# Masks as the stationary operand: 130 moving weight columns instead of 512 moving mask columns in a graph attention layer

## The chip, the cores and the metric

One NeuronCore of a Trainium2 chip runs the whole program. The metric is the device time in microseconds (us). Engines are named as in the profile: PE is the matrix engine (PEld its load of the stationary operand), DVE the vector engine, ACT the scalar engine, POOL the GpSimd engine, SP the engine that issues the transfers.

## The reference, cut to what matters

```
h   = layernorm(x, ln1)                       # x: 8192 x 512
Wh  = h @ W                                   # 8192 x 64
e   = leaky_relu(f_src[:, None] + f_dst[None, :], 0.2)
att = softmax(where(adj > 0, e, -9e15), axis=1)   # adj: 8192 x 8192, int32
x   = x + (att @ Wh) @ fc_w.T + fc_b
m   = gelu(layernorm(x, ln2) @ fc1_w.T + fc1_b) @ fc2_w.T + fc2_b   # hidden 1024
out = x + m
```

A row of the adjacency without a neighbour gets the mean of Wh, since all its scores are equal. `exp(leaky_relu(s + d))` falls apart into two products: where s + d is at least 0 it is `exp(s) * exp(d)`, otherwise `exp(0.2 s) * exp(0.2 d)`. So the kernel needs, for each of the two cases, a 0/1 mask (neighbour and case), and the attention is two matrix products of masks with weights that hold the factor of the column, followed by a factor for each row.

## The kernel before, in words

A prelude computes layer norm 1, Wh, and the two sets of weights `wpos` and `wneg` (each Wh times the column's factor, split into a high and a low part, fp32r, 64 + 64 columns). Then the 8192 rows are done in 16 blocks of 512 (`ib`), and in each block the 8192 neighbours come in 32 steps `q` of two tiles of 128 neighbours. In one step:

- SP loads 512 KB of adjacency (ring `adj_ring`, 4 deep).
- DVE makes the sign of s + d for the two tiles (`sign`, line 702, two instructions) and multiplies it with adj > 0 (`mask_sign`, line 714), in `sign_ring`, 2 deep.
- ACT turns the result into two masks, `mpos` (line 522) and `mneg` (line 523), each 128 neighbours x 1024 (two tiles x 512 rows), fp32r, in a ring of `RM` = 2 steps.
- PE (`attention`, lines 895 to 903) does for each tile one matmul of 512 mask columns against the 128 stationary columns of `wpos[:, j]`, one against `wneg[:, j]`, and for the step four matmuls of 512 columns with 3 stationary columns each, which sum the denominators (`den_pos`, `den_neg`, bf16 in three parts); those four stand side by side in the array.

The MLP runs beside the attention. Each block is cut in two halves of 256 rows; while block `ib` does its attention, the halves of blocks before it go through `fc`, layer norm 2, `fc1` (line 949: 8 hidden tiles, 12 matmuls of 256 columns each), gelu on ACT and `fc2` (line 965: 8 hidden tiles, 6 matmuls of 512 columns each). Tables of numbers at the top (`FC1_AT`, `GELU_AT`, `SPLIT_AT`, `FC2_AT`, `FC_AT`, ...) say at which step of a half each engine does its part. Every engine takes its instructions in the order in which they are written.

Between two blocks stands the epilogue. DVE multiplies the two attention results out of PSUM with rows of factors that were broadcast over the partitions by DMA (`a_bc`, `c_bc`, line 726 and 727), does the same for the denominators (730, 731), then frees the PSUM banks for PE's next block. PE sums the denominators with matmuls against ones (lines 914 and 919, fp32), DVE adds the mean of Wh for rows without neighbours (747, 750), and PE's `fc` (line 927, fp32, four per block) multiplies with `fcw2`. POOL adds fc's bias to x (line 435).

The blocks 2 to 15 are passed in a hardware loop, two blocks in one iteration.

Of the kernel before, what the change touches and what calls it, by code (L numbers as in the profile page):

```python
# [7 lines left out]
ALU = mybir.AluOpType  # L8
# [7 lines left out]
P = 128  # L16
# [3 lines left out]
FE = F + 2  # L20
HID = 2 * D
# [11 lines left out]
RM = 2  # L33
# [7 lines left out]
EPI_CHAIN = 6  # L41
# [19 lines left out]
BIAS_AT = 6  # L61
# [11 lines left out]
FCB_AT = 30  # L73


def gat_layer(nc, x, adj_tiles, w, w_t, a, fc_wt, fc_b, ln1_g, ln1_b, ln2_g, ln2_b,
# [9 lines left out]
    with ctx:  # L86
# [16 lines left out]
        wpos = sb("wpos", [P, NT, 2 * F], F32R)  # L103
        wneg = sb("wneg", [P, NT, 2 * F], F32R)
# [11 lines left out]
        fcw2 = sb("fcw2", [P, D], F32)  # L116
        ident = sb("ident", [P, P], F32)
        ones = sb("ones", [P, P], F32)
        negd = sb("negd", [P, NT], F32)
        den_pos = sb("den_pos", [P, NT, 3], BF16)  # L120
        den_neg = sb("den_neg", [P, NT, 3], BF16)
        mean_wh = sb("mean_wh", [P, 1], F32)
# [24 lines left out]
        sact = part(24, 2)[0:NT, 0:3 * P].rearrange("p (c n) -> p c n", c=3)  # L147

        adj_ring = part(0, 16).bitcast(I32).rearrange("p (r n) -> p r n", r=RA)
        sign_ring = part(16, 4).bitcast(BF16).rearrange("p (r n) -> p r n", r=RM)  # L150
        s_bc = part(20, 4).rearrange("p (r n) -> p r n", r=2)
        a_bc = part(24, 2)
        c_bc = part(26, 2)
        comb = part(28, 2)
        x2 = [part(30 + 4 * i, 4).rearrange("p (t n) -> p t n", t=TS) for i in range(2)]
        xn = part(38, 2)
        tmp = xn
        gl = part(40, 2).rearrange("p (r n) -> p r n", r=2)
        fcb_bc = part(42, 2)
        row3 = c_bc[0:3, :]  # L160
        tail3 = part(24, 1).bitcast(BF16)[0:3, :]
        bias3 = part(44, 1).bitcast(BF16)
        ones3 = part(45, 1).bitcast(BF16)[:, 0:P]
# [12 lines left out]
        ac = small[:, 2:4, :]  # L176
        cols = small[:, 5:9, :]
        bd = small[:, 9:11, :]
# [6 lines left out]
        sac_dram = nc.dram_tensor("sac_dram", (3, N), F32, kind="Internal").ap()  # L185
# [5 lines left out]
        ps_wa, ps_misc = banks[6:8]  # L191
        ps_dt, ps_dmax, _, ps_s = ps_t
        ps_pos, ps_neg, ps_den, ps_x = banks[0:4]
# [13 lines left out]
        fcb_in = sem("fcb_in")  # L207
        carrier = sem("carrier")
        consts_set = sem("consts_set")
        prep_chain = sem("prep_chain")  # L210
# [21 lines left out]
        ac_ps = sem("ac_ps")  # L232
        sact_sb = sem("sact_sb")
        sac_out = sem("sac_out")
# [8 lines left out]
        ac_in = sem("ac_in")  # L243
        ac_free = sem("ac_free")
# [5 lines left out]
        attn_ps_free = sem("attn_ps_free")  # L250
        epi_chain = sem("epi_chain")
        den_parts = sem("den_parts")
        den_sum = sem("den_sum")
        den_read = sem("den_read")
        comb_made = sem("comb_made")
        comb_free = sem("comb_free")
        x_in = [sem("x_in0"), sem("x_in1")]
        xb_made = sem("xb_made")
        bias_chain = sem("bias_chain")
        bias3_made = sem("bias3_made")  # L260
        den_col = sem("den_col")
        den_col_read = sem("den_col_read")
# [39 lines left out]
        def _(sp):  # L302
            sp.dma_start(xin[0], x[0]).then_inc(xin_in[0], 16)
            for dst, src in ((ident[:, :], ident_in),
# [4 lines left out]
                             (fcw2[0:F, :], fc_wt), (fcw2[F:P, :], fc_wt)):  # L309
# [19 lines left out]
            sp.wait_ge(sact_sb, 1)  # L329
            sp.dma_start(sac_dram[0].rearrange("(t p) -> t p", p=P), sact[:, 0, :]).then_inc(sac_out, 16)  # L330
            sp.wait_ge(sac_out, 16)
            sp.dma_start(s_bc[:, 0, :], sac_dram[0:1, 0:BLK].broadcast_to([P, BLK])).then_inc(s_in[0], 16)
            sp.wait_ge(sact_sb, 3)
            for c in range(1, 3):
                sp.dma_start(sac_dram[c].rearrange("(t p) -> t p", p=P), sact[:, c, :]).then_inc(sac_out, 16)

            def block_sp(ib, par, attn, steps):
                first = isinstance(ib, int) and ib == 0
                for q in range(NQ):
# [13 lines left out]
                    if first and q == ROW3_AT:  # L353
                        sp.wait_ge(sac_out, 48)
                        sp.dma_start(row3, fc2_b.broadcast_to([3, D])).then_inc(row3_in, 16)
                    if first and q == FCB_AT:
                        sp.wait_ge(stage2_read, 2)
                        sp.dma_start(fcb_bc, fc_b.broadcast_to([P, D])).then_inc(fcb_in, 16)
                    if attn and q == 3 * NQ // 4:
                        if first:  # L360
                            sp.wait_ge(bias3_made, 1)
                        sp.wait_ge(ac_free, ib + 1)
                        for k, dst in ((1, a_bc), (2, c_bc)):
                            sp.dma_start(dst, sac_dram[k:k + 1, bass.ds(ib * BLK, BLK)]
                                         .broadcast_to([P, BLK])).then_inc(ac_in, 16)
                        sp.wait_ge(s_free, ib + 1)

                        nxt = (ib + 1) % NB
                        sp.dma_start(s_bc[:, 1 - par, :], sac_dram[0:1, bass.ds(nxt * BLK, BLK)]
                                     .broadcast_to([P, BLK])).then_inc(s_in[1 - par], 16)  # L370
# [8 lines left out]
                    if c == LOAD_AT and front:  # L379
                        if has_store(ib, half):  # L380
# [17 lines left out]
        def _(pool):  # L398
            pool.memset(warm[:, :], 0.0).then_inc(consts_set, 1)
            pool.memset(ones[:, :], 1.0).then_inc(consts_set, 1)  # L400
            pool.memset(minus_half[:, :], -0.5).then_inc(consts_set, 1)
            pool.wait_ge(consts_set, 4)
# [20 lines left out]
            def block_pool(ib, par, attn, steps):  # L423
                for half in range(NS):
                    back, front = steps[half]
                    n = 2 * ib - 3 + half
                    odd = half % 2
                    for c in range(HALF):
                        if front and c == BIAS_AT:

                            if isinstance(ib, int) and ib == 1:
                                pool.wait_ge(fcb_in, 16)
                            pool.wait_ge(x_in[odd], ib * 16)
                            for t in range(TS):
                                pool.tensor_tensor(x2[odd][:, t, :], x2[odd][:, t, :], fcb_bc, ALU.add  # L435
                                                   ).then_inc(xb_made, 1)
# [16 lines left out]
        def _(act):  # L453

            act.sem_inc(masks, 2 * RM)
# [578 lines left out]
```

## Time and profile before

| | |
|---|---|
| median of 2 runs | 1906.8 us (1902.84 to 1910.76) |
| profiled execution | span 1900.1 us from first to last instruction; its own device time was not kept, so the span stands for it, 6.7 us under the median |
| PE busy | 1770.1 us, 93% |
| DVE busy | 1608.9 us, 85% |
| ACT busy | 1305.2 us, 69% |
| POOL busy | 460.2 us, 24% |
| DMA | 339.02 MB, mean 178 GB/s |

The ends of matmuls in the profile are modelled, so one matmul's duration overlaps its successor's. What a matmul costs in a stream is read from the distance between two starts. "PEclk" is the granted clock of PE, 1.00 being 2.4 GHz and 0.50 being 1.2 GHz.

### The profile page before, as it was taken

Reading aid. Unit: us, or ns where it says so; the run is one execution under the profiler, and the core shown is the slowest. Engines: PE = TensorE matmul, PEld = TensorE weight load, DVE = VectorE, ACT = ScalarE, POOL = GpSimd, SP = SyncE. Lnnn points to the kernel's source line nnn. Section 1 sums busy time; section 2 is a strip of 40 time slices with the busy share of each in tenths; the row PEclk is TensorE's granted clock in tenths of the full one; section 3 lists DMA queues with packets and bytes.
Section 4 is the critical chain, followed back from the end, with each engine's and each line's share of the span. In section 5 each row is a group of like instructions: output and inputs, shape, how many; then the busy total and the mean of one; then the engine's idle time right before and its main releaser. Section 6 shows DMA issues by size and latency. Waiting matters only on the chain.

```text
span 1900.1 us, 32717 instructions
## 1 busy us (share of the span) xinstructions
PE 1770.1 (93%) x10286; PEld 1253.2 (66%) x10286; DVE 1608.9 (85%) x2404; ACT 1305.2 (69%) x1733; POOL 460.2 (24%) x414
## 2 busy tenths in 40 slices
PE   6978779999989998999999998999989998999998
PEld 6865336666666666766666666666666666666677
DVE  7869898989888998889888998889888988889831
ACT  4546567777767777777767776777767776777732
POOL 1120112222212222222222222222212122222222
PEclk9976689999999999999999999999999999999999
DMA  5515656565655555565556555565646555465510
GB/s 210 201 36 205 216 192 200 184 206 178 206 173 188 181 192 185 172 204 188 206 171 206 173 185 176 181 206 178 210 163 216 174 194 170 169 205 186 185 46 22
DMA packets 96151, 339.02 MB, mean 178 GB/s; under 512 B 11747, under 2 KB 12067, under 8 KB 93926
## 3 DMA queue, kind: packets, MB, share of 16 engines
q1 hardware_dynamic: 95974, 336.82, 52.8%
q8 instruction: 92, 1.51, 0.3%
q14 instruction: 85, 0.70, 0.1%
HBM read 319.90 MB, written 16.88 MB: 177 GB/s over the span
## 4 chain that ended last, share of the span: by engine, by line
issue 62%; POOL 15%; PE 14%; DVE 5%; ACT 2%; DMA 1%; POOLq 0%; SPq 0%; ACTq 0%; DVEq 0%; PEldq 0%
POOL m_lo L445 9%; POOL arena L435 5%; PE bank L848 3%; PE bank L949 3%; PE bank L965 3%; DVE arena L714 1%; PE bank L895 1%; DVE arena L702 1%; PE bank L834 1%; PE bank L896 1%; PE bank L903 1%; DMA arena<-in_adj_tiles 1%; DMA arena<-in_fc_wt 1%; ACT mneg L523 0%; ACT mpos L522 0%
## 5 line engine op out<-in xcount | busy, mean ns | idle before, releaser
L522 ACT ACTIVATE mpos<-arena 128x1024 fp32r<-128x1024 bf16 x512 | 542.3, 1059 | 297.1 <-PE bank L903 152.9
L714 DVE SCALAR_TENSOR_TENSOR arena<-arena 128x1024 bf16<-128x1024 int32 x512 | 674.1, 1317 | 29.6 <-DVE arena L750 4.5
L702 DVE TENSOR_SCALAR arena<-arena,negd 128x512 bf16<-128x512 f32 x1024 | 532.5, 562 | 105.5 <-ACT mneg L523 90.8
L523 ACT ACTIVATE mneg<-arena 128x1024 fp32r<-128x1024 bf16 x512 | 535.6, 1046 | 0.0
L895 PE MATMUL bank<-mpos,wpos 128*128 128x512 f32 x1024 | 458.6, 448 | 53.4 <-ACT mneg L523 28.7
L445 POOL TENSOR_TENSOR m_lo<-arena,m_hi 128x256 fp32r<-128x256 f32 x256 | 215.0, 844 | 927.0 <-ACT m_hi L532 927.0
L896 PE MATMUL bank<-mneg,wneg 128*128 128x512 f32 x1024 | 415.4, 406 | 0.0
L895 PEld LDWEIGHTS bank<-mpos,wpos 128*128 128x128 f32 x1024 | 199.5, 195 | 144.1 <-ACT mneg L523 39.9
L530 ACT ACTIVATE arena<-bank,fc_bias 128x256 f32<-128x256 f32 x256 | 118.7, 464 | 189.1 <-PE bank L949 165.2
L965 PE MATMUL bank<-fc_hi,m_hi 128*128 128x512 f32 x512 | 229.2, 448 | 11.6 <-POOL m_lo L445 10.1
L896 PEld LDWEIGHTS bank<-mneg,wneg 128*128 128x128 f32 x1024 | 200.7, 196 | 43.7 <-issue 14.4
L949 PE MATMUL bank<-h_hi,fc_hi 128*128 128x256 f32 x1024 | 180.5, 300 | 31.5 <-issue 26.9
L903 PE MATMUL bank<-mneg,den_neg 128*3 128x512 bf16 x1024 | 204.5, 396 | 0.0
L903 PE MATMUL bank<-mpos,den_pos 128*3 128x512 bf16 x1024 | 204.4, 396 | 0.0
L965 PE MATMUL bank<-fc_lo,m_hi 128*128 128x512 f32 x512 | 202.0, 394 | 0.0
L965 PE MATMUL bank<-fc_hi,m_lo 128*128 128x512 f32 x512 | 201.5, 394 | 0.0
L949 PEld LDWEIGHTS bank<-h_hi,fc_hi 128*128 128x128 f32 x1024 | 147.8, 195 | 66.6 <-issue 61.1
L903 PEld LDWEIGHTS bank<-mpos,den_pos 128*3 128x3 bf16 x1024 | 42.9, 81 | 192.6 <-issue 192.6
L440 POOL TENSOR_TENSOR rstd<-var_eps,minus_half 128x1 f32<-128x1 f32 x64 | 99.0, 1547 | 288.7 <-DVE var_eps L769 288.7
L949 PE MATMUL bank<-h_hi,fc_lo 128*128 128x256 f32 x1024 | 168.2, 288 | 0.0
L949 PE MATMUL bank<-h_lo,fc_hi 128*128 128x256 f32 x1024 | 167.5, 287 | 0.0
L965 PEld LDWEIGHTS bank<-fc_hi,m_hi 128*128 128x128 f32 x512 | 95.7, 187 | 90.4 <-issue 55.1
(112 smaller groups left out, 1854.9 us busy)
## 6 DMA issues: line engine op xcount, KB each, us to landing
arena<-in_adj_tiles SPq DMA_DIRECT2D x512, 512.0 KB, 3.4
xin<-in_x SPq DMA_DIRECT2D x16, 1024.0 KB, 4.9
arena<-in_x SPq DMA_DIRECT2D x32, 512.0 KB, 4.5
out<-arena SPq DMA_DIRECT2D x32, 512.0 KB, 4.9
arena<-sac_dram SPq DMA_DIRECT2D x49, 256.0 KB, 6.9
arena<-in_fc_wt SPq DMA_DIRECT2D x2, 2048.0 KB, 9.8
fcw<-in_fc_wt SPq DMA_DIRECT2D x2, 128.0 KB, 2.8
arena<-in_fc_b SPq DMA_DIRECT2D x1, 256.0 KB, 4.4
```

The source lines that it names most:

```text
L440: pool.tensor_tensor(rstd[:, t:t + 1], var_eps[:, t:t + 1], minus_half[:, t:t + 1], ALU.pow).then_inc(rstd2, 1)
L445: pool.tensor_tensor(m_lo[:, h % 2, :], gl[:, h % 2, :], m_hi[:, h % 2, :].bitcast(F32), ALU.subtract).then_inc(m_made, 1)
L522: act.activation(mpos[:, q % RM, :], src, ACT.Relu, scale=2.0).then_inc(masks, 1)
L523: act.activation(mneg[:, q % RM, :], src, ACT.Relu, scale=-2.0).then_inc(masks, 1)
L530: act.activation(gl[:, h % 2, :], ps_f[h % 2][:, 0:SUB], ACT.Gelu, bias=fc1_bias[:, h:h + 1])
L702: ins = dve.tensor_scalar(sign_ring[:, q % RM, u * BLK:(u + 1) * BLK], s_bc[:, par, :], negd[:, j:j + 1], 0.5, ALU.is_ge, ALU.subtract)
L714: dve.scalar_tensor_tensor(out=sign_ring[:, q % RM, :], in0=adj_ring[:, q % RA, :], scalar=0.0, in1=sign_ring[:, q % RM, :], op0=ALU.is_gt ...
L895: pe.matmul(ps_pos[:, :], wpos[:, j, :], mpos[:, r, cut], start=(j == 0), stop=(j == NT - 1))
L896: pe.matmul(ps_neg[:, :], wneg[:, j, :], mneg[:, r, cut], start=(j == 0), stop=(j == NT - 1))
L903: ins = pe.matmul(ps_den[o:o + 3, :], dw[:, j, :], half, start=(q == 0), stop=(q == NQ - 1), tile_position=(0, o))
L949: ins = pe.matmul(ps_f[h % 2][:, 0:SUB], wt[:, k, cut], v[:, k, :], start=(i == 0), stop=(i == 3 * KT - 1))
L965: ins = pe.matmul(ps_y[t][:, :], m[:, h % 2, cut], wt[:, h, :], start=False, stop=(h == HT - 1 and i == 2))
```

## The change

In the attention, the operands change places. The masks are now the stationary operand: a tile of 128 neighbours x 128 rows at a time, so 4 for each mask and tile of neighbours. The weights move: `wpos[:, j]` and `wneg[:, j]` now have 2 x 65 columns, the 65th being the factor of the column itself, whose sum is the denominator. So a step has 16 matmuls of 130 columns instead of 4 of 512 and the 4 narrow ones. The results stand with rows on partitions, in three PSUM banks.

The epilogue becomes row-wise: DVE adds high and low parts out of PSUM (three `tensor_reduce`), multiplies with per-row factors, adds the two cases, and takes the denominator and the flag of an empty row from columns. PE transposes the result (4 transposes), ACT copies it (`hp_t`), and `fc` multiplies 66 rows with `fcw`, whose last two rows are fc's bias (plus the mean row for the empty case). POOL's bias addition and the DMA broadcasts of the two factor rows are gone. The mask ring `RM` becomes 4 deep, while `sign_ring` stays 2 deep (`RS`).

```diff
@@ attention (PE)
-                if q == 0:
-                    pe.wait_ge(attn_ps_free, ib + 1)
+                if q == 0 and isinstance(ib, int) and ib == 0:
+                    pe.wait_ge(den_lo, 2)
+                elif q == 0:
+                    pe.wait_ge(acc_read, ib * 3)
                 r = q % RM
                 for u in range(PAIR):
                     j = PAIR * q + u
-                    cut = slice(u * BLK, (u + 1) * BLK)
-                    pe.matmul(ps_pos[:, :], wpos[:, j, :], mpos[:, r, cut], start=(j == 0), stop=(j == NT - 1))
-                    pe.matmul(ps_neg[:, :], wneg[:, j, :], mneg[:, r, cut], start=(j == 0), stop=(j == NT - 1))
-
-                for c, (m, dw) in enumerate(((mpos, den_pos), (mneg, den_neg))):
-                    for u in range(PAIR):
-                        j = PAIR * q + u
-                        o = 32 * (2 * c + u)
-                        half = m[:, r, u * BLK:(u + 1) * BLK].bitcast(BF16)[:, 1::2]
-                        ins = pe.matmul(ps_den[o:o + 3, :], dw[:, j, :], half, start=(q == 0), stop=(q == NQ - 1),
-                                        tile_position=(0, o))
+                    for c, (m, w_j) in enumerate(((mpos, wpos), (mneg, wneg))):
+                        for t in range(TB):
+                            ins = pe.matmul(unit[c][t], m[:, r, u * BLK + t * P:u * BLK + (t + 1) * P], w_j[:, j, :],
+                                            start=(j == 0 and (t == 0 or (c == 0 and t == TB - 1))),
+                                            stop=(j == NT - 1 and (t == 2 or (c == 1 and t == TB - 1))))
                 ins.then_inc(masks_free, 1)
@@ sizes
-RM = 2
+RM = 4
+RS = 2
-        wpos = sb("wpos", [P, NT, 2 * F], F32R)
-        wneg = sb("wneg", [P, NT, 2 * F], F32R)
+        wpos = sb("wpos", [P, NT, 2 * G], F32R)
+        wneg = sb("wneg", [P, NT, 2 * G], F32R)
@@ PE, between the blocks: denominators() goes, this comes (at q == 3)
+            def transpose_heads(ib):
+                pe.wait_ge(epi_chain, ib * EPI_CHAIN + 3)
+                for t in range(TB):
+                    ins = pe.transpose(ps_x[0:F + 2, t * P:(t + 1) * P], hp[:, t, :], ident[:, :])
+                ins.then_inc(hp_ps, 1)
@@ epilogue (DVE)
-                    dve.tensor_tensor(comb, a_bc, ps_pos[:, :], ALU.mult).then_inc(epi_chain, 1)
-                    dve.tensor_tensor(tmp, c_bc, ps_neg[:, :], ALU.mult).then_inc(epi_chain, 1)
...
-                    dve.tensor_tensor(a_bc[0:h, :], a_bc[0:h, :], ps_den[0:h, :], ALU.mult).then_inc(den_parts, 1)
-                    dve.tensor_tensor(a_bc[h:P, :], c_bc[h:P, :], ps_den[h:P, :], ALU.mult).then_inc(den_parts, 1)
...
+                    for dst, src in ((acc[:, 0:3, 0, :], ps_a[:, 0:6 * G]), (acc[:, 0:3, 1, :], ps_b[:, 0:6 * G]),
+                                     (acc[:, 3, :, :], ps_c[:, 0:4 * G])):
+                        dve.tensor_reduce(dst, src.rearrange("p (u h f) -> p u f h", h=2, f=G), AX_X, ALU.add
+                                          ).then_inc(acc_read, 1)
@@ prelude (DVE): the three-part split of the denominator weights goes
-            for i in range(3):
-                for c, ddst in enumerate((den_pos, den_neg)):
...
+            dve.wait_ge(den_hi, 2)
+            for c, wdst in enumerate((wpos, wneg)):
+                dve.tensor_tensor(wdst[:, :, G + F], bd[:, c, :], wdst[:, :, F].bitcast(F32), ALU.subtract
+                                  ).then_inc(den_lo, 1)
```

The order of the instructions on PE in one step of the attention, with the layer norm's transposes that stand ahead of it, was before:

```order
L938 MATMUL bank<-ident,arena 128x128 x4
L886 REGISTER_ALU
L895 MATMUL bank<-mpos,wpos 128x512
L896 MATMUL bank<-mneg,wneg 128x512
L895 MATMUL bank<-mpos,wpos 128x512
L896 MATMUL bank<-mneg,wneg 128x512
L903 MATMUL bank<-mpos,den_pos 3x512 x2
L903 MATMUL bank<-mneg,den_neg 3x512 x2
```

and is now, at the same place:

```order
L891 MATMUL bank<-ident,arena 128x128 x4
L849 REGISTER_ALU
L861 MATMUL bank<-wpos,mpos 128x130 x4
L861 MATMUL bank<-wneg,mneg 128x130 x4
L861 MATMUL bank<-wpos,mpos 128x130 x4
L861 MATMUL bank<-wneg,mneg 128x130 x4
```

Eight matmuls with eight loads of stationary columns (four of 128, four of 3) have become sixteen with sixteen loads of 128; what stands before and after them on PE is unmoved.

On DVE, at the first step of a block (q = 0), between the signs of the next step and the mask of the next step, stood the products out of PSUM:

```order
L702 TENSOR_SCALAR arena<-arena,negd 128x512 x2
L724 ISA
L726 TENSOR_TENSOR arena<-arena,bank 128x512
L727 TENSOR_TENSOR arena<-arena,bank 128x512
L728 ISA
L730 TENSOR_TENSOR arena<-arena,bank 64x512
L731 TENSOR_TENSOR arena<-arena,bank 64x512
L712 REGISTER_ALU
L714 SCALAR_TENSOR_TENSOR arena<-arena 128x1024
```

and now stand the three sums:

```order
L677 TENSOR_SCALAR arena<-arena,negd 128x512 x2
L703 TENSOR_REDUCE arena<-bank 128x3x65 x2
L703 TENSOR_REDUCE arena<-bank 128x130
L687 REGISTER_ALU
L689 SCALAR_TENSOR_TENSOR arena<-arena 128x1024
```

Four instructions that read PSUM have become three, at the same place of the queue; PE's first attention matmul of the block waits for the last of them, as it did before.

## Rows read from the trace of the kernel before

**Rows 1.** The page, busy time of each engine.

```profile
PE 1770.1 (93%) x10286; PEld 1253.2 (66%) x10286; DVE 1608.9 (85%) x2404; ACT 1305.2 (69%) x1733; POOL 460.2 (24%) x414
```

**Rows 2.** Stretches: PE, PEld, DVE, ACT, POOL busy (count), clock, DMA share, GB/s.

```profile
0.00:125.00 125.00, 102.06 (x899) 97.80 (x899) 87.33 (x224) 56.23 (x104) 26.43 (x28) 0.96 0.45 159
...
124.00:241.00 117.00, 84.97 (x343) 49.27 (x342) 104.30 (x139) 74.57 (x79) 11.04 (x4) 0.63 0.55 190
241.00:339.00 98.00, 84.03 (x441) 52.55 (x438) 88.82 (x131) 70.23 (x85) 18.89 (x16) 0.93 0.57 190
547.00:653.00 106.00, 102.25 (x583) 71.50 (x584) 94.18 (x136) 77.25 (x102) 26.92 (x24) 0.98 0.57 187
```

**Rows 3.** Timeline of DVE: start, us; line 726 opens a block's epilogue.

```profile
339.48 0.68 DVE L726 TENSOR_TENSOR arena<-arena,bank 128x512 f32<-128x512 f32 x1
...
1813.29 0.69 DVE L726 TENSOR_TENSOR arena<-arena,bank 128x512 f32<-128x512 f32 x1 [1.98 <-PEq L908]
```

**Rows 4.** Timeline of PE, one step of attention between fc2 and transposes.

```profile
904.98 0.40 PE L965 MATMUL bank<-fc_hi,m_hi 128*128 128x512 f32 x1
...
905.68 0.39 PE L895 MATMUL bank<-mpos,wpos 128*128 128x512 f32 x1
...
906.68 0.39 PE L903 MATMUL bank<-mpos,den_pos 128*3 128x512 bf16 x2
...
907.01 0.66 PE L938 MATMUL bank<-ident,arena 128*128 128x128 f32 x4
907.42 0.47 PE L895 MATMUL bank<-mpos,wpos 128*128 128x512 f32 x1
```

**Rows 5.** Timeline of PE, fc1: four matmuls of 256 columns a row.

```profile
892.15 0.73 PE L949 MATMUL bank<-h_hi,fc_hi 128*128 128x256 f32 x4
892.72 0.64 PE L949 MATMUL bank<-h_hi,fc_lo 128*128 128x256 f32 x4
...
893.67 0.64 PE L949 MATMUL bank<-h_hi,fc_hi 128*128 128x256 f32 x4
```

**Rows 6.** Timeline of PE, fc: one fp32 matmul in two records, then attention.

```profile
793.51 1.13 PE L927 MATMUL bank<-fcw,arena 128*128 128x512 f32 x2
...
794.70 0.40 PE L896 MATMUL bank<-mneg,wneg 128*128 128x512 f32 x1
```

**Rows 7.** Group of PE by form: busy us, mean ns; denominators as columns.

```profile
L914 PE MATMUL bank<-ones,arena 128*128 128x1 f32 x128 | 16.1, 247 | 0.0
```

**Rows 8.** Waits of PE between 339 and 1813 us: total, times, longest.

```profile
PE bank L949 <- issue: 26.9, 6, 5.6
```

**Rows 9.** Waits of ACT in the same stretch.

```profile
ACT mpos L522 <- PE bank L903: 138.9, 183, 2.3
```

**Rows 10.** Timeline of PE in the prelude, the projection with 66 moving columns.

```profile
62.92 1.00 PE L848 MATMUL bank<-arena 128*128 128x66 f32 x8
63.76 0.50 PE L834 MATMUL bank<-ident,xin 128*128 128x128 f32 x3
```

**Rows 11.** Timeline of the loads (PEld): the same projection, then two of fc2.

```profile
62.81 0.97 PEld L848 LDWEIGHTS bank<-arena 128*128 128x128 f32 x8
...
904.18 0.19 PEld L965 LDWEIGHTS bank<-fc_hi,m_hi 128*128 128x128 f32 x1 [0.95 <-POOL m_lo L445]
904.29 0.19 PEld L965 LDWEIGHTS bank<-fc_lo,m_hi 128*128 128x128 f32 x1
```

**Rows 12.** Groups of DVE by form: busy us, mean ns | idle before.

```profile
L726 DVE TENSOR_TENSOR arena<-arena,bank 128x512 f32<-128x512 f32 x16 | 10.9, 682 | 2.8 <-PEq L908 2.8
```

**Rows 13.** Group of ACT by form, the copy of 512 columns out of PSUM.

```profile
L539 ACT CAST h_hi<-bank 128x512 fp32r<-128x512 f32 x64 | 36.9, 576 | 18.4 <-PE bank L938 18.3
```

**Rows 14.** Group of POOL by form, the bias addition.

```profile
L435 POOL TENSOR_TENSOR arena<-arena 128x512 f32<-128x512 f32 x64 | 115.1, 1819 | 36.8 <-DMA arena<-in_x 36.8
```

**Rows 15.** Timeline of DVE ahead of the first attention step.

```profile
124.84 1.82 DVE L623 CAST den_pos<-arena 128x64 bf16<-128x64 f32 x1
...
129.31 0.88 DVE L702 TENSOR_SCALAR arena<-arena,negd 128x512 bf16<-128x512 f32 x2
```

More of the change, by code:

```diff
@@ L453, in _ @@
         def _(act):
-            act.sem_inc(masks, 2 * RM)
+            act.sem_inc(masks, 2 * RS)
             act.sem_inc(wh_sb, 4)
@@ L533, in block_act @@
                                            bias=fc1_bias[:, h:h + 1]).then_inc(gelu_made, 1)
+                    if steps[0][1] and q == HT_AT:
+                        act.wait_ge(hp_ps, ib)
+                        act.copy(hp_t, ps_x[0:F + 2, :]).then_inc(hp_made, 1)
                     for t in range(TS):
@@ L908, in attention @@
                     pe.sem_inc(attn_ps, 1)
-            def denominators(ib, q):
-                if q == 1:
-                    pe.wait_ge(den_parts, ib * 2 + 2)
-                    for t in range(TB):
-                        ins = pe.matmul(ps_x[:, t:t + 1], a_bc[:, t * P:(t + 1) * P], ones[:, 0:1],
-                                        start=True, stop=True)
-                    ins.then_inc(den_col, 1)
-                if q == 3:
-                    pe.wait_ge(den_col_read, ib + 1)
-                    pe.matmul(ps_x[:, :], ones[:, :], a_bc, start=True, stop=True).then_inc(den_sum, 1)
+            def transpose_heads(ib):
[3 more added lines that the diff above has]
+                ins.then_inc(hp_ps, 1)
             def fc(ib, n, half, t):
-                pe.wait_ge(comb_made, ib + 1)
+                pe.wait_ge(hp_made, ib + 1)
+                if isinstance(ib, int) and ib == 0:
+                    pe.wait_ge(fcw_made, 1)
                 if t > 0:
@@ L926, in fc @@
                 c = (half * TS + t) * P
-                pe.matmul(ps_x[:, :], comb[:, c:c + P], fcw2[:, :], start=True, stop=True).then_inc(fc_ps, 1)
-                if half == NS - 1 and t == TS - 1:
-                    pe.wait_ge(fc_ps, n * TS + TS)
-                    pe.sem_inc(comb_free, 1)
+                pe.matmul(ps_x[:, :], hp_t[:, c:c + P], fcw[:, :], start=True, stop=True).then_inc(fc_ps, 1)
             def transpose_rows(n, t):
@@ L989, in block_pe @@
                             ins.then_inc(bias_mm, 1)
-                    if steps[0][1]:
-                        denominators(ib - 1, q)
+                    if isinstance(ib, int) and ib == 0 and q == MEAN_ROW_AT:
+                        pe.wait_ge(mean_made, 1)
+                        pe.matmul(ps_wh[1][0:F + 2, :], mean_col, fcw[0:F, :], start=True, stop=True
+                                  ).then_inc(row_ps, 1)
+                    if steps[0][1] and q == HP_AT:
+                        transpose_heads(ib - 1)
                     for t in range(TS):
```

225 lines of the change are left out of this document (92 added, 133 removed).

## The prediction

> **What bounds the kernel now.** I read the busy shares first, then the stretches, then the timeline of PE. The page gives PE 93%, DVE 85%, ACT 69% [rows 1]; in one full block of 106 us PE is busy 102, DVE 94, ACT 77 [rows 2]. Since the ends of matmuls are modelled, I take PE's need from distances between starts. Fourteen full blocks run from 339.5 to 1813.3 us, 105.3 us each [rows 3]. In one of them PE needs:
>
> - attention: a step takes 907.01 − 905.68 = 1.33 us [rows 4], four matmuls at 0.23 and 0.4 us for the denominators and the gap ahead of them; 32 steps make 42.6 us
> - fc1: three rows of four matmuls last 893.67 − 892.15 = 1.52 us, of which 0.10 is a first load that nothing hides; 0.48 a row without it [rows 5]; 16 × 3 × 0.48 = 23.0
> - fc2: (905.68 − 904.98) / 3 = 0.233 us a matmul [rows 4]; 16 × 6 make 22.4
> - unhidden first loads behind the narrow matmuls, 0.10 each [rows 5], at 22 to 24 places: 2.3
> - fc: from 793.51 to one matmul (0.23) ahead of 794.70, so 0.96 [rows 6]; four make 3.8
> - transposes: four in 907.42 − 907.01 = 0.41 [rows 4]; four groups make 1.6; fc2's bias rows, four of about 0.23 and a gap, 1.1
> - denominators' sums: one fp32 matmul of 512 columns, priced as fc's, and eight records at a load's pace (below), 0.9 + 0.9 = 1.8 [rows 6, 7]
>
> That is 98.6 us. One more gap stands at the turn of the loop, 26.9 us in six turns [rows 8], 2.2 a block. So PE needs 100.8 of the 105.3 us; 4.5 are stalls. ACT waits for PE to free a mask 138.9 us in these 14 blocks [rows 9]: the ring of two ties ACT and DVE to PE, and the stalls come from that. PE bounds, DVE is close behind.
>
> **The attention matmul, the term that decides.** A step gets 16 matmuls of 130 moving columns, each with its own 128 stationary columns of fp32r. The trace has no fp32r matmul of fewer than 256 columns. By columns alone a matmul of 130 would take 0.233 × 130 / 512 = 0.06 us. But the load goes no faster than this: eight loads of 128 columns in the projection last 0.97 us, the last one 0.19 by itself, so 0.111 apart, though each serves only 66 moving columns [rows 11]; the matmuls keep the same pace, eight from 62.92 to 63.76, 0.105 to 0.112 apart [rows 10]; and the loads of fp32r in fc2 start 0.11 apart where nothing else holds them [rows 11]. So the load paces the matmul. The bounds are 0.109 us (the loads alone) and 0.120 (fc1, load and 256 columns together, 0.48 / 4 [rows 5]). I take 0.112, the projection's, since its moving part is as short beside the load as the new one's. A step then costs 16 × 0.112 = 1.79 us against 1.33, a block 57.3 against 42.6: **+14.7 us**.
>
> A page of the Trainium skill speaks for the change: "TensorE: Matmul & The Clock Gate", section "Back-to-back issue gap", puts a sustained stream of load and matmul pairs at about 81 ns for 128 columns. By it a step would cost 1.30 us and the attention nothing more than now. The loads of these rows, 0.111 us apart at full clock, say otherwise, and I follow them.
>
> **The rest of PE.** The narrow matmuls go and with them the unhidden loads, −2.3 (the neighbours are now all of one kind, as inside fc1). The denominators' sums go, −1.8; four transposes come, +0.4 [rows 4]. Need after: 98.6 + 14.7 − 2.3 − 1.8 + 0.4 = 109.6 us.
>
> **What lies beside PE.** DVE's epilogue had seven operations of 512 columns at 0.68 [rows 12], 4.8 us; now three sums out of PSUM of 390, 390 and 260 elements, a product of 520 and a sum of 260, priced per element as the old ones: 1.4 + 0.7 + 0.35, about 2.4 us. DVE needs some 92 us of the block, which costs and gives nothing once PE needs 109.6; if PE were faster, DVE's 92 would be the next floor. The sums stand where PE's next block waits, but fc1 of two hidden tiles (2.9 us) stands on PE ahead of that wait, against 1.4. ACT gets one copy of 512 columns, 0.58 a block [rows 13], to 78 of 112. It stands behind a wait for PE's transposes at step 3, with the masks of step 5 behind it; four buffers of masks cover that. POOL loses 64 additions of 1.82 us [rows 14] and SP 32 broadcasts, both off the path; what becomes late next is nothing, as x is then waited for directly and arrives as early.
>
> **The deeper mask ring** lets ACT run ahead, so the 4.5 us of stalls should mostly go. A stall of PE that comes from POOL's split or the loop's turn stays. I keep 2.2 for the turn and 0.7 for the rest (bounds 0 and 4.5). Block after: 109.6 + 2.2 + 0.7 = 112.5 against 105.3, **+7.2 us, ×14 = +101**.
>
> **Outside the full blocks.** In the first attention block (124 to 241 us) DVE is busy 104 of 117 at a granted clock of 0.63 [rows 2]; PE has no MLP there, and no change is taken. The second (98 us) has half the MLP, PE then needs some 87 and DVE sets it: −1. The split of the denominator weights leaves DVE ahead of the first step, 129.31 − 124.84 = 4.5 us [rows 15], less 0.5 for what replaces it: −4. The last epilogue is shorter, −2. The MLP's tail is unmoved.
>
> Sum: 1900.1 + 101 − 1 − 4 − 2 = 1994 us of span; with the 6.7 us by which the median stands over the span, **2001 us**, 5% slower.
>
> **The rivals.** A change under 2% (about 38 us) is what a measurement of this kernel would hardly tell from none.
>
> 1. *Level.* Loads at 0.109 us and every stall gone: 109.6 − 1.5 + 2.2 = 110.3, at best 108 if the turn of the loop is hidden too; 14 × 3 to 5 − 7 gives +35 to +63, so 1942 to 1970, and a little more luck lands within 2%. For it: 138.9 us of ACT's waits are of this ring. Against: a load pace at the very floor throughout. Chance of ending within 2%: 0.08.
> 2. *Faster: the load hides better than in any row.* If loads of the masks came 0.081 us apart or less, attention costs 41.5, PE's need is 94, and the deep ring brings the block to DVE's 92 to PE's 94 plus the turn, about 97: −8.3 × 14 − 7 = −123, 1784 us. It decides below about 0.100 us a matmul. Against: no stretch of the trace has 128-column loads under 0.105 apart. The page named above is its only support. Chance 0.07.
> 3. *Short fp32r matmuls stream as fp32 does.* The trace has fp32r at one pass only for 256 and 512 columns, where time goes with the columns (0.120 and 0.233). fc's fp32 matmul takes 0.96 against 0.233 [rows 6], four times. If 130 columns were treated so, one costs about 0.22 to 0.24, a step 3.6, the block 42.6 → 115, need 167.6 + 2.9; +65 × 14, plus some 45 in the two blocks before, is about 2860 us. Nothing in the rows excludes it; that 256 shows no trace of it speaks against. Chance 0.09.
> 4. *Load and matmul do not overlap.* Then one costs 0.107 + 0.06 = 0.167, a step 2.7, a block 85.5, need 137.8 + 2.9: +35 × 14 + 20, 2420 us. The projection's pace of 0.111 with 66 columns of two passes (55 ns) speaks against: load and stream fit in one load's time. Chance 0.04.
>
> Rival 4 is what the Trainium skill's page "TensorE: Matmul & The Clock Gate", section "Part 3: Packing small matmuls — row/col tiling", would make of it, as it lets a load overlap a matmul in flight only in another row group; the projection's rows, all in the same row group, contradict it [rows 10, 11].
>
> **How the numbers follow.** The forecast (load-paced, 0.109 to 0.120) has 0.72. Its range: low is 0.109 with no stalls, +35, so 1942; high is 0.120 (61.4 instead of 57.3) with the 4.5 us of stalls kept, 120.4 a block, 14 × 15.1 − 7 = +204, so 2111. With the level case taken in, the range is 1890 to 2115 and holds 0.72 + 0.08, eight in ten. Faster 0.07, within 2% 0.09 (level, and the low edge of the forecast), slower 0.84.
>
> **What would show it.** The starts of attention matmuls 0.11 to 0.12 apart, their loads too, in a step of about 1.8 us; ACT's wait for PE's release grown, not shrunk, as PE is slower than ACT; DVE's busy share down to about 82%; blocks of 112 us; no gap ahead of fc1 and fc2. I am wrong if matmuls stand at 0.06 to 0.10 (rival 2) or over 0.16 (3, 4), if PE shows idle stretches in the block of over 5 us (a new wait, most likely around the transposes at step 3 or the layer norm's at steps 10 and 12), or if the granted clock in the full blocks falls from 0.98. The projection, with matmuls as short, held 0.96 over the first 125 us [rows 2], so I expect no fall.

## The result, and the profile after

The changed kernel takes 2049.5 us (median of 2 runs, 2047.73 to 2051.32) against 1906.8: a ratio of 1.0743, 95% interval 1.0702 to 1.0783. The forecast was 2001 us, 5% slower, with a range of 1890 to 2115.

The page of the changed kernel, busy time of each engine and the granted clock in 40 slices (to be held against [rows 1]):

```profile
PE 1964.9 (96%) x14254; PEld 1841.7 (90%) x14286; DVE 1470.5 (72%) x2366; ACT 1306.9 (64%) x1749; POOL 373.3 (18%) x350
...
PEclk9965558999999999999999999999999999999999
```

The load of the stationary operand, PEld, rose from 66% to 90% of the span. PE is busy 96% of the span, and DVE and ACT have less of it than before.

The timeline of PE, one attention step between two groups of fc1 and fc2, columns start, length, what (to be held against [rows 4, 5]):

```profile
901.06 0.56 PE L861 MATMUL bank<-wpos,mpos 128*128 128x130 f32 x4
...
901.91 0.61 PE L861 MATMUL bank<-wpos,mpos 128*128 128x130 f32 x4
902.36 0.61 PE L861 MATMUL bank<-wneg,mneg 128*128 128x130 f32 x4
902.80 0.69 PE L902 MATMUL bank<-h_hi,fc_hi 128*128 128x256 f32 x4
903.33 0.64 PE L902 MATMUL bank<-h_hi,fc_lo 128*128 128x256 f32 x4
```

Four matmuls of 130 columns take 902.36 − 901.91 = 0.45 us, so one stands 0.112 us behind the other; the whole step takes 902.80 − 901.06 = 1.74 us, against 1.33 before.

The loads at the same place (timeline of PEld):

```profile
901.85 0.53 PEld L861 LDWEIGHTS bank<-wpos,mpos 128*128 128x128 f32 x4
902.29 0.53 PEld L861 LDWEIGHTS bank<-wneg,mneg 128*128 128x128 f32 x4
```

They follow each other without a gap at the same 0.112 us.

Where the time went is read from the start of each block's epilogue on DVE (timeline of DVE, line 703 took the place of line 726 in [rows 3]; then that line's summary, which has its first and last start) and from the stretches between them (columns as in [rows 2]):

```profile
381.17 1.36 DVE L703 TENSOR_REDUCE arena<-bank 128x195 f32<-128x390 f32 x3
...
1964.92 1.37 DVE L703 TENSOR_REDUCE arena<-bank 128x195 f32<-128x390 f32 x3 [2.79 <-PEq L867]
```

```profile
L703 DVE TENSOR_REDUCE arena<-bank x48: 416/554/566, 263.3 to 1965.9; 128x195 f32<-128x390 f32 x32, 128x130 f32<-128x260 f32 x16
```

```profile
133.00:263.00 130.00, 125.85 (x578) 123.55 (x578) 95.00 (x127) 68.58 (x70) 5.46 (x1) 0.50 0.46 164
263.00:381.00 118.00, 115.94 (x686) 110.09 (x686) 81.47 (x130) 70.37 (x85) 13.33 (x12) 0.73 0.45 150
...
491.00:603.00 112.00, 109.57 (x833) 102.41 (x834) 84.33 (x132) 77.33 (x102) 22.41 (x20) 1.00 0.52 172
603.00:717.00 114.00, 110.43 (x824) 103.57 (x826) 83.96 (x133) 77.19 (x102) 20.84 (x20) 0.97 0.50 169
```

| part of the span | before | after | difference |
|---|---|---|---|
| up to the first epilogue | 241.3 | 263.3 | +22.0 |
| second block | 98.2 | 117.9 | +19.7 |
| the 14 full blocks | 1473.8 (105.3 each) | 1583.7 (113.1 each) | +109.9 |
| from there to the end | 86.8 | 84.6 | −2.2 |
| span | 1900.1 | 2049.5 | +149.4 |

So three quarters of the loss are in the full blocks, 7.8 us each, and a good quarter, 41.7 us, in the first two, where the forecast had taken 5 us off (4 in the prelude, 1 in the second block). In the first attention block the granted clock is 0.50 throughout, PE is busy 126 of 130 us, and DVE, which set this block before with 104 of 117 us busy [rows 2], is idle a quarter of it. Of PE's time there, 14.4 us are 64 matmuls of one column for a bias (line 939), which the kernel before has too, at 13.3 us. The timeline of PE at the start of that block, and at the place in the second where fc1 comes in:

```profile
133.07 1.08 PE L861 MATMUL bank<-wpos,mpos 128*128 128x130 f32 x4 [7.23 <-issue]
133.95 1.05 PE L861 MATMUL bank<-wneg,mneg 128*128 128x130 f32 x4
134.80 1.05 PE L861 MATMUL bank<-wpos,mpos 128*128 128x130 f32 x4
...
327.63 0.64 PE L902 MATMUL bank<-h_hi,fc_hi 128*128 128x256 f32 x4
328.11 0.64 PE L902 MATMUL bank<-h_hi,fc_lo 128*128 128x256 f32 x4
```

At the lower level four matmuls take 0.85 us, 0.213 each, so a step 3.4 us, where DVE needs 95.0 / 32 = 3.0. Only within the first matmuls of fc1 (0.48 us for four from 327.63 on) is the upper level back.

The waits of DVE and of ACT from 345 to 1940 us (who waited for whom: us in total, times, longest):

```profile
DVE arena L677 <- ACT mneg L503: 262.0, 106, 6.4
```

```profile
ACT arena L510 <- PE bank L902: 242.6, 57, 7.6
ACT mpos L502 <- DVE arena L689: 158.5, 92, 6.3
```

In these blocks ACT no longer waits for a free mask buffer. It waits at gelu for fc1, with masks queued behind it, and DVE waits for ACT.

### The profile page after: what moved, and what is told of

Read it like the earlier page. It is cut to its first block, busy times and chain, and to the rows that moved or that the text cites. A ratio compares the mean times of both kernels' runs of the same rounds, so it can differ in the third digit from the quotient of the medians.

```text
span 2049.5 us, 40419 instructions
## 1 busy us (share of the span) xinstructions
PE 1964.9 (96%) x14254; PEld 1841.7 (90%) x14286; DVE 1470.5 (72%) x2366; ACT 1306.9 (64%) x1749; POOL 373.3 (18%) x350
## 4 chain that ended last, share of the span: by engine, by line
PE 93%; issue 3%; DVE 2%; DMA 1%; ACT 1%; SPq 0%; POOL 0%; ACTq 0%; DVEq 0%; POOLq 0%; PEldq 0%
PE bank L861 46%; PE bank L902 19%; PE bank L918 18%; PE bank L883 3%; PE bank L815 3%; PE bank L891 1%; PE bank L801 1%; PE bank L939 1%; PE bank L913 1%; DVE arena L689 1%; DMA arena<-in_adj_tiles 1%; PE bank L872 0%; DVE arena L677 0%; SPq L308 0%; DMA xin<-in_x 0%
## 5 line engine op out<-in xcount | busy, mean ns | idle before, releaser
L861 PE MATMUL bank<-wpos,mpos 128*128 128x130 f32 x4096 | 680.3, 291 | 21.2 <-PE bank L918 8.1
L677 DVE TENSOR_SCALAR arena<-arena,negd 128x512 bf16<-128x512 f32 x1024 | 457.4, 489 | 303.2 <-ACT mneg L503 288.6
L861 PEld LDWEIGHTS bank<-wpos,mpos 128*128 128x128 f32 x4096 | 599.0, 205 | 77.7 <-issue 52.3
L861 PE MATMUL bank<-wneg,mneg 128*128 128x130 f32 x4096 | 667.4, 288 | 0.0
L861 PEld LDWEIGHTS bank<-wneg,mneg 128*128 128x128 f32 x4096 | 582.6, 205 | 0.0
L425 POOL TENSOR_TENSOR m_lo<-arena,m_hi 128x256 fp32r<-128x256 f32 x256 | 242.4, 952 | 1047.7 <-ACT m_hi L512 1047.7
L902 PEld LDWEIGHTS bank<-h_hi,fc_lo 128*128 128x128 f32 x1024 | 145.8, 197 | 0.0
L902 PEld LDWEIGHTS bank<-h_lo,fc_hi 128*128 128x128 f32 x1024 | 145.5, 197 | 0.0
L512 ACT ACTIVATE m_hi<-bank,fc_bias 128x256 fp32r<-128x256 f32 x256 | 119.9, 468 | 0.0
L918 PEld LDWEIGHTS bank<-fc_hi,m_lo 128*128 128x128 f32 x512 | 96.0, 188 | 22.0
```

Source lines behind the costliest of these rows:

```text
L425: pool.tensor_tensor(m_lo[:, h % 2, :], gl[:, h % 2, :], m_hi[:, h % 2, :].bitcast(F32), ALU.subtract).then_inc(m_made, 1)
L512: act.activation(m_hi[:, h % 2, :], ps_f[h % 2][:, 0:SUB], ACT.Gelu, bias=fc1_bias[:, h:h + 1]).then_inc(gelu_made, 1)
L677: ins = dve.tensor_scalar(sign_ring[:, q % RS, u * BLK:(u + 1) * BLK], s_bc[:, par, :], negd[:, j:j + 1], 0.5, ALU.is_ge, ALU.subtract)
L861: ins = pe.matmul(unit[c][t], m[:, r, u * BLK + t * P:u * BLK + (t + 1) * P], w_j[:, j, :], start=(j == 0 and (t == 0 or (c == 0 and t == ...
L902: ins = pe.matmul(ps_f[h % 2][:, 0:SUB], wt[:, k, cut], v[:, k, :], start=(i == 0), stop=(i == 3 * KT - 1))
L918: ins = pe.matmul(ps_y[t][:, :], m[:, h % 2, cut], wt[:, h, :], start=False, stop=(h == HT - 1 and i == 2))
```

## The experiments

Two readings had to be told apart in the full blocks: that a load of 128 fp32r columns paces the new matmul, and that something else in a matmul of 130 columns does. Then there was the clock in the first two blocks, and the part of the mask ring.

**The mask ring, in both kernels.**

```diff
-RM = 4
+RM = 2
```

> The changed kernel with the mask ring back at 2. Theory (PE is the only bound, its matmuls paced by loads): the swap alone costs what it costs, and the ring of four took away at most the 4.5 us of stalls a block that the kernel before had. So blocks grow from 113.1 us to between 113 and 117.5, 2050 to 2110 us in all, more of ACT's wait on PE. Rival (the deep ring had no part, PE's queue hides it): within 0.5% of 2049.5 us.

Measured 2051.4 us (4 runs), ratio 1.0773, 1.072 to 1.0826 to the kernel before: the same as with the ring of four. The other way round, the kernel before with the deeper ring:

```diff
-RM = 2
+RM = 4
+RS = 2
@@ sign_ring keeps two buffers
-        sign_ring = part(16, 4).bitcast(BF16).rearrange("p (r n) -> p r n", r=RM)
+        sign_ring = part(16, 4).bitcast(BF16).rearrange("p (r n) -> p r n", r=RS)
```

> The kernel before with the mask ring at 4 (sign ring at 2) and its operands as they were. Theory: PE needs 100.8 us of a block of 105.3, the ring was the reason for the stalls, so the block falls to 101 to 102.5: 1906.8 - 14 x 2.8 to 4.3 gives 1845 to 1868 us. Rival (the stalls come from POOL's split, DVE and the loop's turn, not from the ring): 1895 to 1907 us.

Measured 1896.3 us (10 runs), ratio 0.9944, 0.9918 to 0.9971. The theory fell. A gain of 0.6% is there, not the 2 to 3% that 4.5 us of stalls in a block would have been. The run also has the smaller DMA scratch of the changed kernel (`dynamic_dma_scratch_size=1024`, a part of the change that its description leaves out), so the 0.6% is what both do together. The stretches of this run:

```profile
441.00:546.00 105.00, 100.50 (x582) 69.64 (x581) 92.03 (x136) 76.94 (x102) 28.77 (x24) 1.00 0.55 189
```

The full blocks take 104.8 us (338.5 to 1806.1 us) for 105.3, with PE busy 100.5 of the 105 shown. PE's waits in the 14 blocks of the kernel before name what the ring could give:

```profile
PE bank L965 <- POOL m_lo L445: 9.0, 14, 0.6
...
PE bank L895 <- ACT mpos L522: 4.1, 14, 0.4
```

PE was short of a mask once a block, 4.1 us in all, although ACT waited 138.9 us for a free one [rows 9]. With the ring of four this row is gone, and PE's waits at the turn of the loop and for POOL are 24.3 and 6.2 us instead of 26.9 and 9.0. That is the order of the 0.5 us a block. So most of what I had called stalls was not the ring's. PE's waits other than at the turn make 26 us, 1.9 a block. After each turn PE also stands at the lower level for some matmuls, which my sum had priced at the upper one:

```profile
548.75 1.00 PE L949 MATMUL bank<-h_hi,fc_hi 128*128 128x256 f32 x4 [4.35 <-issue]
549.54 1.05 PE L949 MATMUL bank<-h_hi,fc_lo 128*128 128x256 f32 x4
550.40 1.05 PE L949 MATMUL bank<-h_lo,fc_hi 128*128 128x256 f32 x4
```

Four take 0.86 us there instead of 0.48; the six rows of this place take 4.46 us (to 553.21) where 3.0 were counted, some 0.6 us a block. The rest of the 4.5 us, about 2, I can't assign.

**Fewer moving columns.** This kernel leaves the low parts of the weights out of the products.

```diff
-                            ins = pe.matmul(unit[c][t], m[...], w_j[:, j, :],
+                            ins = pe.matmul(unit[c][t][:, 0:66], m[...], w_j[:, j, 0:66],
```

> The changed kernel with 66 of the 130 moving columns in each attention matmul (the low parts of the weights are left out of the product). Theory (the load of 128 stationary columns paces the matmul): starts stay 0.111 to 0.112 us apart at full clock and 0.213 at half clock, time 2045 to 2052 us. Rival (the moving columns still count beside the load): 27 ns less a matmul at full clock, 16 x 32 x 14 of them, down to about 1860 us.

Measured 2165.7 us (2 runs), slower by 116 us than with 130 columns; the expected time missed, the expected pace did not. The timeline of PE and of its loads:

```profile
901.27 0.61 PE L861 MATMUL bank<-wpos,mpos 128*128 128x66 f32 x4
901.72 0.61 PE L861 MATMUL bank<-wneg,mneg 128*128 128x66 f32 x4
```

```profile
900.80 0.53 PEld L861 LDWEIGHTS bank<-wneg,mneg 128*128 128x128 f32 x4
901.24 0.53 PEld L861 LDWEIGHTS bank<-wpos,mpos 128*128 128x128 f32 x4
```

0.45 us for four, as with 130 columns: half the moving columns save nothing, the load paces. What neither side had expected is in the stretches:

```profile
391.00:507.00 116.00, 115.20 (x832) 107.43 (x832) 84.33 (x133) 77.07 (x103) 21.13 (x20) 0.94 0.50 166
...
988.00:1111.00 123.00, 119.94 (x833) 111.78 (x832) 84.71 (x133) 77.38 (x103) 20.62 (x20) 0.90 0.46 157
```

The 14 full blocks (390.8 to 2070.1 us) have a mean granted clock of 0.92, single ones 0.88 to 0.97, and take 120.0 us each, where the kernel with 130 columns had a mean of 0.99 (0.96 to 1.00) and 113.1 us. That is 96 us of the 116. In the profiled executions another 8 are a longer prelude, whose length differs from one execution to the next (DVE comes to line 582 at 120.6 us instead of 112.4). PE is as densely occupied, 120 of 123 us. In the last block shown the clock falls in the middle of the stream, with no wait of PE before it:

```profile
1011.28 0.66 PE L861 MATMUL bank<-wpos,mpos 128*128 128x66 f32 x4
1011.74 1.04 PE L861 MATMUL bank<-wneg,mneg 128*128 128x66 f32 x4
1012.60 0.77 PE L918 MATMUL bank<-fc_hi,m_hi 128*128 128x512 f32 x1
```

So a busy PE was no guard against the lower level, even in blocks that hold the whole MLP beside the attention.

**The clock in the first two blocks.** One burst first:

```diff
+                if isinstance(ib, int) and ib == 0 and q == 1:
+                    for _d in range(16):
+                        pe.matmul(ps_y[1][:, :], wpos[:, 0, 0:P], mpos[:, r, 0:BLK], start=True, stop=True)
```

> The changed kernel with sixteen extra matmuls of 512 moving columns ahead of the second attention step of the first block (their result goes to an unused bank). Theory: the granted clock is at its lower level from 116 to 327 us only because nothing lifted it after the idle stretch of the prelude; one burst of full-width matmuls lifts it and, as in the projection, the load-paced matmuls then hold it: the first two blocks lose 25 to 40 us, 2005 to 2030 us in all. Rival (load-paced attention alone cannot hold the upper level in this stretch): the clock falls back within the block, and the time is 2045 to 2057 us, the burst's 3.4 to 6.8 us being added.

Measured 2054.2 us (4 runs), ratio 1.0761, 1.071 to 1.0812: nothing gained. The timeline of PE behind the burst:

```profile
155.66 0.56 PE L864 MATMUL bank<-wpos,mpos 128*128 128x130 f32 x4
...
163.00 0.61 PE L864 MATMUL bank<-wneg,mneg 128*128 128x130 f32 x4
165.39 1.12 PE L864 MATMUL bank<-wpos,mpos 128*128 128x130 f32 x4 [1.79 <-ACT mneg L503]
166.31 1.05 PE L864 MATMUL bank<-wneg,mneg 128*128 128x130 f32 x4
```

The burst did lift the clock, and the load-paced matmuls behind it stood 0.112 us apart for 7.8 us. Then PE had used up ACT's masks, waited 1.79 us, and went on at 0.213. The block took 130.1 us from its first matmul to its epilogue (146.9 to 276.9), against 130.2 without the burst. So the saving that the theory promised did not come. Whether the fall came from the wait or from the short streams, this run does not separate. Why the projection had held it with 66 moving columns of fp32, among transposes [rows 2, 10], stays open; no run took it apart. Then a steady feed, four extra matmuls of 512 columns at every second step (24 steps in the first block and a half), and at every step:

```diff
+                if isinstance(ib, int) and (ib == 0 or (ib == 1 and q < HALF)) and q % 2 == 1:
+                    for _d in range(4):
+                        pe.matmul(ps_y[1][:, :], wpos[:, 0, 0:P], mpos[:, r, 0:BLK], start=True, stop=True)
```

> The changed kernel with four extra matmuls of 512 moving columns at every second attention step of the first block and of the first half of the second (their result goes to an unused bank). Theory (the lower clock in these 211 us is what costs the 40 us that the full blocks do not explain, and it comes from short moving streams alone): the clock is mostly at its upper level there, the first block is set by DVE again at about 117 us after the first attention matmul or less, and the time falls by 20 to 40 us, to 2010 to 2030. Rival (the clock stays low whatever is fed, or the first two blocks are long for another reason): the extra matmuls add 24 x 1.7 = 41 us, 2090 us.

Measured 2028.7 us (4 runs), ratio 1.0632, 1.0573 to 1.0692: 21 us faster than the changed kernel, for doing more. The expected clock came only in the second block (0.93 over 102 us); in the first it was 0.67 over 127 us.

> As the run with extra full-width matmuls, but four of them at every attention step (but the first) of the first block and of the first half of the second. Theory: the granted clock follows how much of the time columns are streamed; with twice the feed it stays at its upper level, where a step costs 1.8 + 0.9 us, less than DVE needs; the first two blocks then take 100 to 112 and 98 us, and the time is 2005 to 2022 us. Rival (the feed pays for itself at best): the first block stays at 125 us or more, 2028 us or above.

Measured 2027.2 us (4 runs), ratio 1.0649, 1.0592 to 1.0706. The stretches of the two blocks in this run:

```profile
133.00:245.00 112.00, 105.04 (x702) 96.83 (x701) 94.67 (x127) 68.26 (x70) 5.45 (x1) 0.89 0.55 191
245.00:354.00 109.00, 106.04 (x746) 98.16 (x746) 80.71 (x129) 69.97 (x85) 13.34 (x12) 0.94 0.49 162
```

With the clock at 0.89 instead of 0.50 the first block takes 112 us instead of 130, as expected; the second takes 109 instead of 118, not the 98 expected, since the feed itself occupies it. In all 27 us of the 41.7 come back although 46 x 4 matmuls were added, at 0.23 us each some 42 us of PE's time. That the lower clock, and not the work, made the first two blocks long is shown. That all 41.7 us are the clock's is only likely: some 15 us remain. They go with the feed itself in the second block (15 steps at about 0.93 us, an estimate) and with the first, where PE fell to the lower level once more, behind a wait of 1.34 us for ACT at 207.65, and stayed there to about 225 us. Waits of 0.86 us at 144 and 151 had no such fall behind them.

**The type of the stationary operand.** Both kernels with masks and weights in bf16. The two parts of a weight then keep about 16 bits of it; nothing else is changed, but that the kernel before reads its bf16 masks as they are for the denominators.

```diff
-        wpos = sb("wpos", [P, NT, 2 * G], F32R)
+        wpos = sb("wpos", [P, NT, 2 * G], BF16)
-        mpos = sb("mpos", [P, RM, PAIR * BLK], F32R)
+        mpos = sb("mpos", [P, RM, PAIR * BLK], BF16)
...
-                                      wdst[:, tiles, 0:F].bitcast(F32), ALU.subtract).then_inc(low_made, 1)
+                                      wdst[:, tiles, 0:F], ALU.subtract).then_inc(low_made, 1)
```

> The changed kernel with masks and both parts of the weights in bf16 (the two parts then hold some 16 bits of a weight). Theory (the load of 128 stationary fp32r columns is the price of the new operand order): if bf16 columns load faster, the matmuls stand 0.07 to 0.09 us apart, a step costs 1.1 to 1.4 us, PE needs 87 to 97 us of a block and DVE's 84 to 92 come near; 14 x 16 to 24 us less and a shorter first block, 1660 to 1820 us. Rival (a load costs the same for any type): starts stay 0.107 to 0.112 apart, 2040 to 2055 us.

Measured 1728.3 us (4 runs), ratio 0.908, 0.9007 to 0.9152: the change turned from 7% slower to 9% faster than the kernel before. The timelines of PE and of its loads:

```profile
903.04 0.39 PE L861 MATMUL bank<-wpos,mpos 128*128 128x130 bf16 x4
...
903.49 0.39 PE L861 MATMUL bank<-wpos,mpos 128*128 128x130 bf16 x4
903.72 0.39 PE L861 MATMUL bank<-wneg,mneg 128*128 128x130 bf16 x4
903.92 0.48 PE L918 MATMUL bank<-fc_hi,m_hi 128*128 128x512 f32 x1
```

```profile
903.21 0.27 PEld L861 LDWEIGHTS bank<-wneg,mneg 128*128 128x128 bf16 x4
903.43 0.27 PEld L861 LDWEIGHTS bank<-wpos,mpos 128*128 128x128 bf16 x4
```

Four matmuls in 0.23 us, 0.057 each: close to the moving columns' time (130 columns at 2.4 GHz are 0.054), and the run with 66 columns below shows that it is theirs. A step of attention costs 903.92 − 903.04 = 0.88 us, less than the 1.33 before. The stretches say what bounds now:

```profile
410.00:504.00 94.00, 86.54 (x859) 74.54 (x859) 88.84 (x135) 78.45 (x106) 19.27 (x21) 1.00 0.60 207
```

Blocks of 93.5 us (327.5 to 1636.4 us), with DVE busiest. The 14 full blocks give 275 us of what is gained on the fp32r version, the first two most of the rest: the granted clock is not at its upper level there either, but PE no longer bounds them. The kernel before got the same types:

> The kernel before with masks and both parts of the weights in bf16. Theory: its attention matmuls are paced by 512 moving columns, not by loads, so only the gaps at unhidden first loads shrink, 0.05 to 0.1 us at some 60 places of a block: 3 to 5 us a block, 1840 to 1870 us. Rival (type does not matter there): 1895 to 1910 us.

Measured 1881.1 us (4 runs), ratio 0.9846, 0.9791 to 0.9901. The direction is the expected one, the size is not: 1.5%, blocks of 103.8 us. Nor is it the expected cause. The timeline of PE:

```profile
904.10 0.38 PE L896 MATMUL bank<-mneg,wneg 128*128 128x512 bf16 x1
904.32 0.38 PE L895 MATMUL bank<-mpos,wpos 128*128 128x512 bf16 x1
904.53 0.38 PE L896 MATMUL bank<-mneg,wneg 128*128 128x512 bf16 x1
```

The matmuls of 512 columns stand about 0.217 us apart in bf16, against 0.233 of fp32r [rows 4]. Over 128 of them that is 2 us a block, an estimate that by itself covers the 1.5 measured. With 512 moving columns the load was hidden anyway, so its speed buys next to nothing. The win needs both, the new order and the fast load.

With 66 moving columns of bf16, low parts left out:

> The bf16 version with 66 of the 130 moving columns (the low parts of the weights are left out of the product). Theory (at bf16 the moving columns pace the matmul, 0.057 us for 130): starts come closer, to 0.03 to 0.05 us, wherever the load of 128 bf16 columns then sets the pace, which this run reads; the time stays near 1728 us, as DVE bounds, or grows by up to 5% where the granted clock falls as it did with 66 fp32r columns. Rival (0.057 is the load's pace already): starts unchanged.

Measured 1747.2 us (one run). The timelines of PE and of its loads:

```profile
901.77 0.28 PE L861 MATMUL bank<-wpos,mpos 128*128 128x66 bf16 x4
901.89 0.28 PE L861 MATMUL bank<-wneg,mneg 128*128 128x66 bf16 x4
```

```profile
901.74 0.19 PEld L861 LDWEIGHTS bank<-wpos,mpos 128*128 128x128 bf16 x4
901.86 0.19 PEld L861 LDWEIGHTS bank<-wneg,mneg 128*128 128x128 bf16 x4
```

Four in 0.12 us, 0.030 each. So loads of 128 bf16 columns can follow each other every 0.030 us, against 0.112 of fp32r. Masks and weights changed their type together, so no run shows whether the moving operand's type has a part in it. The mean clock of this run is 0.905, against 0.94 to 0.95 with 130 columns. That this made it slower is not shown: it is a single run, its prelude was 11 us longer, and its blocks took 94.6 us, where those of the next run, with 130 columns, took 94.5.

The Trainium skill states this difference in "TensorE: Matmul & The Clock Gate", section "Weight-path perf modes — Fast Weight Load (FWL) and DoubleRow": a fast load is on where 128 stationary columns are loaded and their type is not FP32, and it measured about twice as fast. The trace agrees on the condition, if fp32r counts as FP32, and shows more than the page's factor: 0.112 us against at most 0.030, at least 3.7 times.

**The rings at bf16.** First the mask ring of two again:

> The bf16 version of the changed kernel with the mask ring at 2. Theory (a ring of masks pays only where PE is not the bound, since it lets ACT and DVE, which now set the time, run past PE's MLP stretches): blocks of 93.7 us grow by 2 to 6, 1755 to 1815 us. Rival (the ring has no part here either): within 0.5% of 1728 us.

Measured 1728.7 us (4 runs), ratio 0.9051, 0.9017 to 0.9086: no part here that the medians show, and the theory fell. Then the sign ring, in which DVE works ahead of ACT:

```diff
-RS = 2
+RS = 4
-        sign_ring = part(16, 4).bitcast(BF16).rearrange("p (r n) -> p r n", r=RS)
+        sign_ring = sb("sign_ring", [P, RS, PAIR * BLK], BF16)
@@ attention
-                pe.wait_ge(masks, ib * (2 * NQ) + (2 * q + 6))
+                pe.wait_ge(masks, ib * (2 * NQ) + (2 * q + 2 + 2 * RS))
```

> The bf16 version of the changed kernel with a sign ring of four in place of two. Theory (DVE sets the blocks now, 92 to 95 us of 93.7, and its waits on ACT are only 27 us in all): up to 2 us a block fewer, 1695 to 1728 us. Rival (the remaining gaps are the turn of the loop and POOL's split, which the ring does not touch): within 0.5% of 1728 us.

Measured 1689.5 us (4 runs), ratio 0.8857, 0.881 to 0.8905: somewhat more than expected. DVE's waits for ACT in the full blocks of the version with two sign buffers:

```profile
DVE arena L677 <- ACT mneg L503: 28.3, 43, 1.3
```

This row has no counterpart with four buffers, where the blocks take 91.3 us (323.5 to 1601.5 us), 2.2 us less in each of the 14. This version, 11% faster than the kernel before, is the best of the case.

## Why the prediction was right, and where it was wrong

- **The attention matmul, paced by the load.** Forecast 0.112 us, measured 0.112, and the run with 66 columns shows that it is the load. The whole step is a little shorter than I reckoned: 1.74 us instead of 1.79, 1.6 us a block.
- **Unhidden loads.** I let all 2.3 us go. About half stayed: the first row of fc1 behind attention takes 903.33 − 902.80 = 0.53 us, where 892.72 − 892.15 = 0.57 stood before and 0.48 is the pace inside [rows 5].
- **PE's need and the stalls.** The block came out at 113.1 us for 112.5 forecast, but two terms of that sum were false and cancelled. The count of PE's need was some 4 us too small (short waits that are not the ring's, the lower level behind each turn of the loop, and about 2 us that stay unassigned), and the same time had been put down as stalls that the deeper ring would take. Both ring runs contradict it: the ring's part is some 0.5 us a block. The forecast took 2.3 + 3.8 = 6.1 us off for loads and stalls; with the measured step, 32 × (1.74 − 1.33) − 1.8 + 0.4 − 7.8 = 3.9 us went. These 2.2 us too many and the 1.6 us by which the step was priced too high nearly cancel, which is luck. Which gaps went with the narrow matmuls, beside half of the unhidden loads, no run takes apart.
- **The first two blocks.** This step failed. "No change is taken" in the first, −1 in the second; measured +22 (with a prelude shorter by 1.6 us instead of 4: attention starts at 133.1 after 134.7) and +19.7. I had seen the granted clock of 0.63 and DVE as the bound there [rows 2], but priced PE at the upper level. At the lower one a load-paced step costs twice as much, 3.4 us, more than DVE's 3.0; so PE became the bound, and with its 130 columns a load it did not get the clock back until fc1 came in. The forecast of 2001 fell short by 48.5 us: 46.7 of them are this step (41.7 and the 5 taken off), 9 are the full blocks. The other way go the 6.7 us that were added for the median over the span, as the median after is no longer than its span.
- **"Held 0.96 over the first 125 us, so I expect no fall."** The comparison with the projection was a bad guide: the attention by itself did not regain the upper level after the idle stretch, and after the burst it held it only up to PE's next longer wait. In the full blocks, beside the MLP, the expectation held, with 0.96 to 1.00.
- **DVE and ACT.** DVE's three sums take 1.52 us for 1.4 forecast. Its busy share in a block is 75%, not 82%: the sign operations take a mean of 489 ns instead of 562. ACT's wait for PE grew as forecast, but it stands at gelu, not at the masks.
- **The rivals.** None came true on these types. Rival 2, a faster load, is what bf16 gave: I had worked out 97 us a block and 1784 us for loads 0.081 us apart or less; it was 93.5 and 1728 us at 0.057. The 81 ns for 128 columns of the Trainium skill's page "TensorE: Matmul & The Clock Gate", section "Back-to-back issue gap", is met by neither type: 112 ns for fp32r, 57 for bf16, both at 130 columns. Rival 3 is excluded: four passes of 130 columns would need 0.217 us at 2.4 GHz, and the pace is 0.112. Rival 4 had 0.167 and is excluded by the same pace. So is, for these matmuls, the sentence on row groups in the Trainium skill's section "Part 3: Packing small matmuls — row/col tiling" of the same page, as load and stream overlap here in the same row group.

## What to carry to other kernels

Count the loads of the stationary operand, not only the moving columns: where each load serves fewer columns than it takes to load, the load is the price, and its type sets it (0.112 us for 128 columns of fp32r, at most 0.030 of bf16). A 0/1 operand is exact in bf16 and can stand on the stationary side in that type, and an operand swap that loses in fp32r, as here by 7%, can win there, as here by 9%. Where PE runs at the lower granted clock, price its work at that level before calling another engine the bound; and before a wait of one engine is taken for a stall of the bounding one, look whether the bounding one has a gap there.

## What the runs showed of the hardware that I had not expected

- The granted clock stayed at its lower level for 211 us (116 to 327 us), with PE busy 126 of 130 us in the block from 133 to 263. At a pace of 0.112 us, the full blocks had a mean of 0.99 with 130 columns and of 0.92 with 66, and with 66 it fell without a wait of PE before it. Sixteen matmuls of 512 columns in one burst lifted it for some 8 us, up to a wait of 1.79 us; four at every step kept the block at a mean of 0.89. What exactly the chip reacts to, these runs do not show.
- Adding 184 matmuls made a kernel 22 us faster (2049.5 to 2027.2 us).
- For fp32r at 130 columns the pace of 0.112 us excludes four passes over the columns (4 × 130 at 2.4 GHz, 0.217 us); two (0.108) would hide behind the load and are not excluded.
- At the lower clock the load-paced matmuls take 0.213 us instead of 0.112: the load slows with the matmuls.
- Matmuls of 512 columns stood 0.217 us apart in bf16 and 0.233 in fp32r, in streams where the load was hidden in both.
